# Storing the attention's rows ahead of the wait for the second half of the context buffer

### What is the reference?

```python
x = x + tanh(g_xattn) * attention(layernorm(x), ctx, mask)      # 16 x 100 x 512, context 16 x 722 x 512
h = layernorm(x)
gates = softmax(h @ gate_w + gate_b)                            # 8 experts
top_g, top_i = top_k(gates, 2)
y = gelu(gelu(h @ w1[e] + b1[e]) @ w2[e] + b2[e]) @ w3[e] + b3[e]   # for the two experts e of each row
x = x + tanh(g_ffn) * sum(top_g * y)
```

### What does the change do?

In each body the wait for the rows and their store (`store`) now stand ahead of the wait for the second context half and its load. The wait for the store's end and for `x2`, now in a function of its own (`stored`), and the load of the next rows stay behind. At the two other places where a store is issued, the order is as it was.

```diff
         def store(t):
             sp.wait_ge(x1_step, 2 * t + 2)
             sp.dma_start(out_rows(out, t), x_res[:]).then_inc(x1_stored, 16)
+
+        def stored(t):
             sp.wait_ge(x2_ready, t + 1)
             sp.wait_ge(x1_stored, 16 * t + 16)
...
-        def store_and_load(b, t):
-            store(t)
+        def load_after(b, t):
+            stored(t)
             if t < IN_ROWS:
                 sp.wait_ge(router_dot, E * t + E)
             sp.dma_start(x_res[:], batch_rows(x, b)).then_inc(xres_loaded, 16)
...
                 load_ctx(after, 0)
                 if b == 0:
                     load_normed(2)
+            if t is not None:
+                store(t)
+            if after is not None:
                 sp.wait_ge(ctx_lo, 4 * n + 4)
                 load_ctx(after, 1)
             if t is not None:
-                store_and_load(b, t)
+                load_after(b, t)
...
                 if which == 1:
-                    store_and_load(B - 1, B - 2)
+                    store(B - 2)
+                    load_after(B - 1, B - 2)
...
         load_early()
         store(B - 1)
+        stored(B - 1)
         sp.wait_ge(spare_filled, 32 * TPB)
```

### What does the profiler show before the change?

One profiled execution on the slowest core, in us unless ns is written; L12 is line 12 of the kernel. 1 busy time (PEld: TensorE's weight loads), 2 busy tenths in 40 slices (PEclk: granted clock), 3 DMA queues, 4 the chain that ended last, 5 costly groups with the idle time before them and its releaser, 6 DMA issues.

```text
span 1834.4 us, 39866 instructions
## 1 busy us (share of the span) xinstructions
PE 1777.2 (97%) x14694; PEld 1539.8 (84%) x14694; DVE 1244.4 (68%) x3382; ACT 953.3 (52%) x1780; POOL 181.7 (10%) x271
## 2 busy tenths in 40 slices
PE   9999999999999999999999999999999999999997
PEld 8878878777887887887788777787799999999997
DVE  5567676776676767777677646656777777777773
ACT  4645555545555555555555534544555555555551
POOL 1110100100110010010010001000000111101000
PEclk9999999999999999999999999999999999999999
DMA  8972222222222122122211459998866666666661
GB/s 269 384 277 60 82 74 59 65 82 62 69 76 63 60 82 70 50 78 83 59 56 52 152 188 375 377 354 304 275 214 211 206 221 210 213 203 209 209 212 39
DMA packets 123229, 292.68 MB, mean 160 GB/s; under 512 B 17859, under 2 KB 36291, under 8 KB 123088
## 3 DMA queue, kind: packets, MB, share of 16 engines
q1 hardware_dynamic: 99664, 225.46, 36.3%
q0 software_dynamic: 23424, 65.30, 12.1%
HBM read 244.04 MB, written 46.66 MB: 158 GB/s over the span
## 4 chain that ended last, share of the span: by engine, by line
PE 47%; DMA 2%; DVE 1%; issue 0%; ACT 0%; POOL 0%; SPq 0%; POOLq 0%; ACTq 0%; DVEq 0%
PE bank_rows L2357 21%; PE bank_rows L2372 6%; PE bank_rows L2411 4%; PE bank_rows L2438 3%; PE bank_rows L2397 3%; PE bank_rows L706 2%; PE bank_rows L720 2%; PE bank_rows L858 2%; DMA stage<-in_L_ffn_w 1%; PE bank_rows L768 1%; PE bank_rows L844 1%; PE bank_rows L2449 1%; PE bank_rows L779 1%; PE bank_rows L758 1%; PE bank_rows L2332 1%; PE bank_rows L795 0%
## 5 line engine op out<-in xcount | busy, mean ns | idle before, releaser
L1170 ACT ACTIVATE probs<-probs,neg_max 100x722 f32<-100x722 f32 x248 | 221.0, 892 | 105.0 <-DVE neg_max L1521 105.0
L1514 DVE CUSTOM_DVE_ANT_0 probs<-bank_rows,mask_sb 100x362 f32<-100x362 f32 x496 | 234.2, 528 | 6.9 <-PE bank_rows L758 6.8
L2601 DVE TENSOR_TENSOR w_low<-stage,w_high 128x1024 fp32r<-128x1024 f32 x176 | 212.9, 1222 | 36.1 <-ACT w_high L2505 35.5
L706 PE MATMUL bank_rows<-ctx_high,wk_high 128*128 128x360 f32 (+1 forms) x512 | 191.9, 375 | 41.2 <-DVE k_low L1487 41.1
L1175 ACT ACTIVATE p_t<-bank_rows 121x600 f32<-121x600 f32 x256 | 171.3, 669 | 71.3 <-PE bank_rows L768 68.9
L2505 ACT ACTIVATE w_high<-stage 128x1024 fp32r<-128x1024 f32 x176 | 183.4, 1056 | 34.8 <-DMA stage<-in_L_ffn_w 34.7
L2357 PE MATMUL bank_rows<-h_low,w_high 128*128 128x256 f32 x704 | 199.3, 283 | 0.0
L2357 PE MATMUL bank_rows<-h_high,w_low 128*128 128x256 f32 x704 | 199.3, 283 | 0.0
L2357 PE MATMUL bank_rows<-h_high,w_high 128*128 128x256 f32 x704 | 199.2, 283 | 0.0
L2528 ACT ACTIVATE gelu<-bank_rows,biases 128x256 f32<-128x256 f32 x176 | 82.1, 473 | 219.6 <-PE bank_rows L2357 200.6
L768 PE MATMUL bank_rows<-ident,probs 100*121 100x100 f32 x1488 | 180.6, 257 | 1.3 <-ACT p_t L1175 1.3
(11 more groups left out here) (250 smaller groups left out, 3893.1 us busy)
## 6 DMA issues: line engine op xcount, KB each, us to landing
stage<-in_L_ffn_w SPq DMA_DIRECT2D x240, 512.0 KB, 4.4
plain_w<-in_L_ffn_w SPq DMA_DIRECT2D x15, 2048.0 KB, 12.2
expert_in_rows<-filling POOLq DMA_DIRECT2D x8, 3341.0 KB, 19.3
router_rows<-in_gate_rows POOLq DMA_DIRECT2D x112, 200.0 KB, 3.3
ctx_raw<-in_ctx SPq DMA_DIRECT2D x16, 720.0 KB, 4.9
ctx_raw<-in_ctx SPq DMA_DIRECT2D x15, 724.0 KB, 4.3
xs_sb<-expert_in_rows SPq DMA_DIRECT2D x11, 514.0 KB, 5.2
b_sb<-in_L_ffn_b SPq DMA_DIRECT2D x19, 256.0 KB
```

The lines of the kernel that those rows point to most:

```text
L706: last = nc.tensor.matmul(bank[:, 0:size], wk_hl[a][:, c, m * P:(m + 1) * P], ctx_t[b][half][:, c, :], start=(c == 0 and s == 0), stop=(c ...
L1170: nc.scalar.activation(p, p, ACT.Exp, bias=neg_max[:, h:h + 1], scale=-1.0, accum_out=exp_sum[:, h:h + 1]).then_inc(probs_ready, 1)
L1514: nc.vector.tensor_tensor_reduce(out=probs_of(b, g)[:, q, at], in0=score_bank[q][0:S, 0:size], in1=mask_sb[:, at], scale=-1.0, scalar=BIG, ...
L2601: nc.vector.tensor_tensor(lo, src, hi.bitcast(F32), ALU.subtract).then_inc(chunk_lo[which], 1)
```

### How long did it take before?

| | before |
|---|---|
| median of 3 runs | 1838.06 us (1837.78 to 1840.04) |
| the profiled execution | 1836.11 us, span 1834.4 us |
| TensorE matmul busy | 1777.2 us (97%) |
| VectorE busy | 1244.4 us (68%) |
| ScalarE busy | 953.3 us (52%) |
| mean granted TensorE clock | 0.982 |

### Faster or slower?

The kernel now needs 3.4% less time.

The changed kernel took 1775.01 us (median of 4 runs, 1774.65 to 1776.09), against 1838.34 us for the kernel before in the same comparison: 63.3 us less, a ratio of 0.9655 with a 95% interval of 0.9638 to 0.9672.

A forecast was written before the change was run, and what follows sets the result against it. TensorE was taken to set the pace, standing still once in each of 13 bodies. 1838 less 37 (idle) and 21 (clock) gave 1780 us, put at 1782 for what may be given back, range 1774 to 1803.

The forecast's parts named there:

- What bounds the kernel: Attention: TensorE sets the pace and stands still once in each of 13 bodies, 41.1 us in all, waiting for k_low.
- The idle term: TensorE's wait for k_low in 13 bodies: up to 37 us won, about 4 of the 41.1 us left.
- The clock term: Matmuls right after TensorE's gap run at the lower clock; without the gap, 1.6 us won per body, 21 us in 13.
- What may be given back: The next wait behind the removed one, ScalarE's exponentials or VectorE's dots near router reloads; time put at 1782, not 1780 us.
- The way to the slower side: SyncE's in-order queue holds the second half's load for the rows; TensorE waits for context: 1845 us, slower by over 0.2% 0.02.
- Why the store ended late: Rows ready at 434.1 us, store issued only at 448.4, behind the wait for the second context half and its load.

### Why was the prediction right in its causes, and which of its terms were off?

The main cause: the router's dot products on VectorE overwrite the buffer that is being stored, so they waited for the store's end, 37.4 us over 13 batches. Behind them in VectorE's order stands `k_low`, VectorE's part of a unit of keys, which frees TensorE's PSUM bank. TensorE idled for it 41.1 us before and 3.5 us after the change, and the matmuls behind each of these gaps ran at the lower clock: TensorE's busy time in those 13 bodies was 23.9 us longer before the change. With the store left in its late place and only the dots' wait taken away, by letting them write over another buffer, the kernel took 1773.7 us, the changed kernel 1775.0 us.

- **What bounds the kernel.** Said: TensorE sets the pace and stands still once in each of 13 bodies, through the store, the dots and `k_low`. Right; 61.5 of the 61.6 us of span lie in those 13 bodies.
- **The idle term.** Said: 37 us, with 4 of the 41 left. Measured: 37.6 us less wait for `k_low`, 3.5 us left, half a microsecond in every second body.
- **The clock term.** Said: 21 us, at 1.6 us for each of 13 bodies, because the twelve matmuls behind the gap take 3.9 us instead of 2.0. Measured: TensorE's busy time in the 13 bodies fell from 810.7 to 786.9 us with the same instructions, 23.9 us or 1.8 us in each, and the mean granted clock of the whole kernel rose from 0.982 to 0.998. With the gap left in and filled with matmuls of no use, the kernel took 20.4 us less than before, 1.7 us for each of the 12 bodies whose clock then held. So the cause was right and the term some 3 us short. The twelve matmuls take 2.2 us at the full clock and not 2.0, but they were not all that ran slowly: in one body before the change the gap ended at 390.60 us, the twelve matmuls took 3.9 us, and TensorE stayed at the lower clock (0.50) for 2.3 us more. In the rows below, which go by stretches of time, TensorE's busy time stands behind the length of the stretch, and the granted clock is the third number from the end.

```profile
390.60:394.50 3.90, 3.90 (x12) 3.51 (x12) 2.77 (x12) 0.00 (x0) 1.07 (x2) 0.50 0.42 143
394.50:396.80 2.30, 2.30 (x41) 1.83 (x44) 1.10 (x4) 0.56 (x1) 0.05 (x1) 0.50 0.28 93
396.80:400.00 3.20, 3.20 (x40) 2.55 (x33) 3.02 (x12) 1.93 (x4) 0.25 (x1) 1.00 0.03 5
```

- **What may be given back.** Said: about 2 us, for the next wait behind the removed one. Nothing was: no wait of TensorE in these bodies grew. Of the 7 us between the 1782 us said and the 1775 us measured, this term makes 2, the clock term 3 and the idle term half a microsecond. The rest is that the medians differ by 63.3 us where the profiled executions differ by 61.6.
- **The way to the slower side.** Said: the in-order queue would hold the second half's load back for the rows. It did not; in the body looked at the rows were ready 13.9 us before that load went out, and the waits view has no wait of any engine for the context's load.
- **Why the store ended late.** The prediction told of the late issue (448 us, where 434 was possible) behind the wait and the load together, and did not tell apart what the lateness costs and what the load in front costs. With the store issued as late as before, but ahead of the load instead of behind it, the kernel took 1782.6 us, 54.6 us less than the kernel before beside it: VectorE's wait for the store was 6.1 us where it had been 37.4. The 200 KB of the store were released 3.0 to 3.1 us after their issue in six of the seven bodies that still waited, against 5.1 to 7.0 us behind the 720 KB of a load. So the lateness did its harm mostly together with the load in front; the last 8 us or so are those of the early issue alone.

On the queue, the Trainium skill, "DMA: Bandwidth & Descriptors", section "Queues, rings and completion order", says that on each DMA engine the descriptors of one ring are consumed in ring order, and that SyncE has one such row of rings. The traces here agree: the same store, issued at the same point of the body, was released 2 to 3 us sooner when the load was issued behind it. Whether that is the order in the rings alone or also the load's traffic beside it was not tried.

On the clock, the Trainium skill, "TensorE: Matmul & The Clock Gate", section "Terms", gives the penalty as the time at the lower clock times one less that clock's share of the full one, here one half. By the mean clocks that would be 33 us before (0.018 of 1834.4) and 3.5 us after, an estimate of 29.5 us for the change. The busy time shows 25.1 us over the whole span, so the page's sum came out high here. Part of the low stretches lay in idle time, where a slow clock costs nothing: in one body before, the clock was already at 0.50 for the last 2.4 us of the gap (same columns; TensorE is busy for 0.00 us of it).

```profile
454.84:457.26 2.42, 0.00 (x0) 0.00 (x0) 2.16 (x8) 0.00 (x0) 1.19 (x2) 0.50 0.07 24
```

### What carries over to other kernels?

Where an engine waits for the end of a store only because it reuses the buffer as scratch, look first for another place to write; it cost nothing here and was worth as much as moving the store. Where a small store must end soon, issue it ahead of a large load of the same queue and not behind it. And price a gap of TensorE at more than its length: here gaps of 2.5 to 4.5 us, 3.2 us on average, brought 1.8 us of slow matmuls each on top.

### What did the runs show of the hardware?

- A gap of 2.54 to 4.49 us in each body was followed by matmuls at the lower of the two clock levels (starts 0.30 us apart, 0.17 otherwise) for 3.0 to 6.2 us. Gaps of 0.5 to 0.6 us in the same place were not, and neither was one of 1.85 us with 2.2 us of useless matmuls ahead of it; one of 3.04 us with the same fill was.
- Useless matmuls in a gap made the kernel faster by 20.4 us (1816.8 against 1837.2 us), with the gap's cause untouched.
- A store of 200 KB was released 5.1 to 7.0 us after its issue with a load of 720 KB ahead of it in its queue, and 3.0 to 3.1 us after it with none ahead, but 5.8 us in the first body.
